# Conv1 on raw channel-major x with the scaling behind it, and the normalised input only as seeds in conv3's banks

## The edit

The host also sends x channel-major (xt). For groups 0 to 3 z is still written, transposed and copied; from group 4 on conv1 reads xt as it is, with weights from which the mean over channels is taken (w1_mid), so that the mean of x drops out. The inverse deviation of each token is written to DRAM and read back broadcast over partitions, and VectorE multiplies conv1's result by it (scale_conv1) into SBUF, from where the window evictions read. z is no longer stored for the residual: x times (inverse + 1) less the scaled mean, which is z + x, is written as seeds into conv3's banks, four tiles by ScalarE and three by VectorE, the bias is added there by two matmuls in every group, and the residual is one pass, max(conv3 + z + x, x). Four feature operations of groups 1 to 11 move from VectorE to GpSimd. The statistics of x and their inverse come one step earlier, tokens are ordered differently over partitions, and the load order of the first steps is written out.

```diff
-BEHIND = 5
-
-
-ACT_TILES, ACT_FIRST, FIRST = 3, 2, 5
+BEHIND = 6
+
+
+ACT_TILES, ACT_FIRST = 2, 3
+ACT_SEEDS = 4
 LAST_FREE = 3
+BY_TRANSPOSE = 4
+TRANSPOSED, BROADCAST = 4, 3
+WHOLE = 3 * P
 
...
+                def load_transposed(g):
+
+                    if g >= TRANSPOSED:
+                        sp.wait_ge(c1_psum, g - TRANSPOSED + 1)
+                    sp.dma_start(xt_sb[:, g % TRANSPOSED], xt[g]).then_inc(xt_loaded[g % TRANSPOSED], 16)
+
+                def write_inverse(g):
+
+                    w = g % RING
+                    sp.wait_ge(ln_steps, N_LN * (g + 1))
+                    halves = rows[g].rearrange("(o i) -> o i", o=NO)
+                    sp.dma_start(halves[:, 0:WHOLE].rearrange("o (p j) -> p o j", j=3),
+                                 rs_sb[:, w, 0, 0:8].rearrange("p (o j) -> p o j", o=NO)[:, :, 0:3]).then_inc(inv_written, 16)
+                    sp.dma_start(halves[:, WHOLE:NH], rs_sb[:, w, 0, 3:4]).then_inc(inv_written, 16)
+
+                def read_inverse(g):
+
+                    s = g % BROADCAST
+                    sp.wait_ge(inv_written, 32 * (g - BY_TRANSPOSE + 1))
+                    if g >= BY_TRANSPOSE + BROADCAST:
+                        sp.wait_ge(u_ready, g - BY_TRANSPOSE - BROADCAST + 1)
+                    halves = rows[g].rearrange("(o i) -> o i", o=NO)
+                    for h in range(2):
+                        sp.dma_start(inv_rows[CM * h:CM * h + CM, s], halves[:, None, :].to_broadcast([NO, HALF, NH])).then_inc(inv_loaded[s], 16)
 
                 def copy_rows(g):
...
+                load(0)
+                load(1)
+                load(2)
+                load(3)
+                load_late(0)
+                load(4)
+                load(5)
+                copy_rows(0)
+                copy_rows(1)
+                load(6)
+                load_transposed(4)
+                copy_rows(2)
+                write_inverse(4)
+                load_transposed(5)
+                read_inverse(4)
+                copy_rows(3)
+                load(7)
+                load_transposed(6)
+                for step in range(FILLED + 2, STEPS):
+                    at(step - 3, GROUPS, write_inverse)
+                    at(step, GROUPS, load)
+                    at(step - 4, GROUPS, copy_rows)
+                    at(step - 3, GROUPS, read_inverse)
+                    at(step - 1, GROUPS, load_transposed)
+                    stores(step - 11)
                 for v in range(RING):
                     sp.wait_ge(out_stored[v], 16 * PAIRS)
...
                 def conv1(g):
 
-
-                    v = g % RING
-                    pe.wait_ge(zt_ready, g + 1)
-                    if g >= 1:
-                        pe.wait_ge(win_ready, 2 * g)
+                    v = g % TRANSPOSED
+                    if g < BY_TRANSPOSE:
+                        pe.wait_ge(zt_ready, g + 1)
+                        if g == 0:
+                            pe.wait_ge(w1_ready, 1)
+                        else:
+                            pe.wait_ge(win_ready, 2 * g)
+                    else:
+                        pe.wait_ge(xt_loaded[v], 16 * (g // TRANSPOSED))
+                        if g == BY_TRANSPOSE:
+                            pe.wait_ge(win_ready, 2 * g)
+                        else:
+                            pe.wait_ge(u_ready, g - BY_TRANSPOSE)
                     if g >= 6:
                         pe.wait_ge(h1_ready, 2 * (g - 6) + 1)
-
-                    shown = min(g - 7, GROUPS - 1)
-                    if shown >= 0:
-                        pe.wait_ge(yt_ready, shown + 1)
                     for h in range(2):
                         for o in range(NO):
                             b = NO * h + o
-                            last = nc.tensor.matmul(p1[32 * b:32 * b + 32, 0:NH].rearrange("p (j a) -> p j a", j=NJ),
-                                                    w1_sb[:, HALF * h:HALF * h + HALF], zt_sb[:, v].rearrange("p j t -> p (j t)")[:, NH * o:NH * o + NH].rearrange("p (j a) -> p j a", j=NJ),
-                                                    start=True, stop=True)
+                            block, weights = slice(32 * b, 32 * b + 32), w1_mid[:, HALF * h:HALF * h + HALF]
+                            if g < BY_TRANSPOSE:
+                                whole = xt_sb[:, v, 4 * P * o:4 * P * o + WHOLE].rearrange("p (j t) -> p t j", j=3)
+                                nc.tensor.matmul(p1[block, 0:WHOLE].rearrange("p (t j) -> p t j", j=3), weights, whole, start=True, stop=True)
+                                last = nc.tensor.matmul(p1[block, WHOLE:NH], weights, xt_sb[:, v, WHOLE + CM * o:WHOLE + CM * o + CM],
+                                                        start=True, stop=True)
+                            else:
+                                last = nc.tensor.matmul(p1[block, 0:NH], weights, xt_sb[:, v, NH * o:NH * o + NH], start=True, stop=True)
...
-                    if g >= BIAS_COPIED:
-                        pe.wait_ge(bias3_ready, g - BIAS_COPIED + 1)
-                    elif g >= 1:
-                        pe.wait_ge(x1_steps, 2 * g - 1)
-                    for o, lo, hi in ((0, 0, 512), (1, 512, NT)) if g < BIAS_COPIED else ():
-                        rows = slice(CM * o, CM * o + CM)
-                        nc.tensor.matmul(p3[:, lo:hi].rearrange("p (j c) -> p j c", c=C), ones_bf[rows],
-                                         bias3[rows, None, :].to_broadcast([CM, (hi - lo) // C, C]), start=True, stop=True, skip_group_check=True)
+                    pe.wait_ge(seeds_act_ready, g + 1)
+                    pe.wait_ge(seeds_dve_ready, g + 1)
+                    for o, lo, hi in ((0, 0, 512), (1, 512, NT)):
+                        part = slice(CM * o, CM * o + CM)
+                        nc.tensor.matmul(p3[:, lo:hi].rearrange("p (j c) -> p j c", c=C), ones_bf[part],
+                                         bias3[part, None, :].to_broadcast([CM, (hi - lo) // C, C]), start=False, stop=True, skip_group_check=True)
                     pe.wait_ge(h2_ready, g + 1)
                     for n in range(NJ // 2 + 1):
                         for o in range(NO):
 
-                            rows = slice(CM * o, CM * o + CM)
-                            j = n + 4 * o if n < NJ // 2 else NJ // 2
-                            lo, hi = max(P * j, NH * o), min(P * (j + 1), NH * (o + 1))
-                            last = nc.tensor.matmul(p3[lo - P * j:hi - P * j, P * j:P * j + P], h2_sb[rows, lo - NH * o:hi - NH * o], w3_sb[rows],
+                            part = slice(CM * o, CM * o + CM)
+                            whole = n < NJ // 2
+                            j = n + 4 * o if whole else NJ // 2
+                            tokens = h2_sb[part, n:WHOLE:3] if whole else h2_sb[part, WHOLE:NH]
+                            to = slice(0, P) if whole else part
+                            last = nc.tensor.matmul(p3[to, P * j:P * j + P], tokens, w3_sb[part],
...
+                    if c == 0 and g < H1_APART:
+                        pe.wait_ge(u_ready, min(g + 6, GROUPS) - BY_TRANSPOSE)
...
+                    src = p1[block, 0:NH] if g < BY_TRANSPOSE else u_sb[block, g % 2]
...
-                def bias_out(g):
-
-                    if g < BIAS_COPIED:
-                        return
-                    act.wait_ge(x1_steps, 2 * g - 1)
-                    nc.scalar.copy(p3[:, 0:NT].rearrange("p (j c) -> p j c", c=C), bias3_wide[:, None, :].to_broadcast([P, NJ, C])).then_inc(bias3_ready, 1)
-
-                def normalise_act(g, part):
+                def normalise_act(g):
 
                     v = g % RING
-                    if part == 0:
-                        act.wait_ge(rs_steps, N_RS * (g + 1))
-                        if g >= RING:
-                            act.wait_ge(x1_steps, 2 * (g - RING + 1))
-                    for j in range(act_tiles(g) - 1) if part == 0 else range(act_tiles(g) - 1, act_tiles(g)):
-                        last = nc.scalar.activation(z_sb[:, v, j], x_sb[:, v, j], ACT.Identity,
+                    act.wait_ge(rs_steps, N_RS * (g + 1))
+                    if g >= 2:
+                        act.wait_ge(zt_psum, g - 1)
+                    for j in range(act_tiles(g)):
+                        last = nc.scalar.activation(z_sb[:, g % 2, j], x_sb[:, v, j], ACT.Identity,
                                                     scale=rs_sb[:, v, 0, j:j + 1], bias=rs_sb[:, v, 1, j:j + 1])
-                    if part == 1:
-                        last.then_inc(z_act_ready, 1)
+                    last.then_inc(z_act_ready, 1)
+
+                def seeds_act(g):
+
+                    v = g % RING
+                    act.wait_ge(rs_steps, N_RS * (g + 1))
+                    if g == 0:
+                        act.wait_ge(p3_marked, 1)
+                    else:
+                        act.wait_ge(x1_steps, g)
+                    for j in range(ACT_SEEDS):
```

(144 more changed lines are left out.)

347 lines of the change are left out of this document (154 added, 193 removed).

## The computation

```python
# x: [32, 56, 56, 128] f32; LN = (v - mean) / sqrt(var + eps) over the 128 channels
z  = LN(x, 1e-6)
h  = relu(bn1(conv1x1(z, w1)))          # 128 -> 64
h  = relu(bn2(conv3x3_grouped(h, w2)))  # 64 -> 64, groups of 2 channels
h  = bn3(conv1x1(h, w3))                # 64 -> 128
x1 = x + relu(h + z)
y  = LN(x1, 1e-5)
# per token: nibbles decoded from y, two small three-layer networks on them,
# their rounded results written back as one-hot additions to y
out = x1 + ffn(y)
```

## Where the time went without the edit

| what | value |
|---|---|
| time, median of 3 runs | 158.18 us |
| span of the profiled execution | 156.0 us |
| TensorE busy | 144.6 us (93%) |
| VectorE busy | 134.7 us (86%) |
| ScalarE busy | 108.5 us (70%) |
| GpSimd busy | 117.1 us (75%) |
| bytes moved | 16.95 MB, queue 1 at 34.7% of 16 engines |
| z tiles on GpSimd (L946) | 60 at 574 ns |
| copy of transposed z (L694) | 14 at 903 ns |
| statistics of two tiles (L1067) | 42 at 418 ns |
| granted TensorE clock, cores | 0.986 to 0.996 |

### Profiler output for the unedited kernel

One profiled execution on the slowest core, in us unless ns is written; L12 is line 12 of the kernel. 1 busy time (PEld: TensorE's weight loads), 2 busy tenths in 40 slices (PEclk: granted clock), 3 DMA queues, 4 the chain that ended last, 5 costly groups with the idle time before them and its releaser, 6 DMA issues.

```text
span 156.0 us, 3989 instructions; the slowest of 8 cores (155.3 to 156.0 us)
## 1 busy us (share of the span) xinstructions
PE 144.6 (93%) x1265; PEld 88.6 (57%) x1265; DVE 134.7 (86%) x493; ACT 108.5 (70%) x223; POOL 117.1 (75%) x287
## 2 busy tenths in 40 slices
PE   7998989997979999999999999999999999998950
PEld 3344444444356584857667584857565656875720
DVE  0589499989999998898989998797979899999881
ACT  3038995558677889798988989798776464565720
POOL 8567748034725999898997999899959999998600
PEclk9999999999999999999999999999999999999997
DMA  4675872234270240626042710235020500230077
GB/s 108 170 220 145 287 184 72 60 118 101 83 178 4 52 120 10 164 118 162 20 84 96 269 35 0 60 118 181 4 52 17 219 4 4 89 152 0 0 295 293
DMA packets 6724, 16.95 MB, mean 109 GB/s; under 512 B 944, under 2 KB 2992, under 8 KB 6704
## 3 DMA queue, kind: packets, MB, share of 16 engines
q1 hardware_dynamic: 6560, 16.56, 34.7%
q10 hardware_dynamic: 144, 0.15, 0.4%
HBM read 7.13 MB, written 6.42 MB: 87 GB/s over the span
## 4 chain that ended last, share of the span: by engine, by line
PE 63%; DVE 16%; DMA 11%; issue 3%; POOL 2%; ACT 2%; SPq 0%; POOLq 0%
PE p L455 16%; DMA xo_sb<-x_dram 11%; PE pm L537 10%; PE p L481 9%; PE p L537 7%; PE pt L411 5%; PE p L430 5%; PE ph L521 5%; PE p L569 3%; DVE stats L1067 2%; POOL z_sb L946 2%; DVE xo_sb L1136 1%; DVE stats L1075 1%; DVE l_sb L1056 1%; PE ph L498 1%
## 5 line engine op out<-in xcount | busy, mean ns | idle before, releaser
L932 POOL TENSOR_SCALAR xo_sb<-xo_sb,rs_sb 128x128 f32<-128x128 f32 x98 | 52.9, 553 | 0.2
L946 POOL TENSOR_SCALAR z_sb<-xo_sb,rs_sb 128x128 f32<-128x128 f32 x60 | 33.7, 574 | 2.7 <-POOL rs_sb L920 2.7
L455 PE MATMUL p<-win,late_sb 128*32 128x448 f32 x336 | 34.3, 539 | 0.1
L758 ACT ACTIVATE h_sb<-ph 123x512 f32<-123x512 f32 (+1 forms) x38 | 19.8, 522 | 6.4 <-PE ph L521 6.1
L708 ACT ACTIVATE win<-p,bn_bias,bn_scale 64x448 f32<-64x448 f32 x28 | 20.2, 722 | 5.1 <-PE p L430 4.0
L916 POOL TENSOR_SCALAR rs_sb<-stats 128x14 f32<-128x14 f32 x19 | 5.0, 263 | 23.2 <-DVE rs_sb L1123 23.0
L455 PEld LDWEIGHTS p<-win,late_sb 128*32 128x32 f32 x336 | 10.8, 109 | 19.1 <-issue 18.9
L537 PE MATMUL pm<-h_sb,late_sb 123*126 123x256 f32 (+1 forms) x108 | 21.3, 336 | 0.0
L1067 DVE BATCH_NORM_STATS2 stats<-xo_sb 128x6 f32<-128x256 f32 x42 | 16.5, 418 | 5.2 <-DMA xo_sb<-x_dram 5.1
L537 PEld LDWEIGHTS pm<-h_sb,late_sb 123*126 123x126 f32 x108 | 17.0, 188 | 3.6 <-issue 2.2
L481 PE MATMUL p<-w_sb,h_sb 64*128 64x128 f32 (+1 forms) x224 | 18.0, 286 | 0.0
(11 more groups left out here) (114 smaller groups left out, 252.9 us busy)
## 6 DMA issues: line engine op xcount, KB each, us to landing
out_dram<-xo_sb SPq DMA_DIRECT2D x14, 448.0 KB, 2.9
xo_sb<-x_dram SPq DMA_DIRECT2D x13, 448.0 KB, 4.0
win<-win SPq DMA_DIRECT2D x24, 114.0 KB, 2.3
late_sb<-late_dram SPq DMA_DIRECT2D x1, 544.0 KB, 7.0
win<-win SPq DMA_DIRECT2D x4, 85.5 KB, 2.2
xo_sb<-x_dram SPq DMA_DIRECT2D x1, 256.0 KB, 4.0
xo_sb<-x_dram SPq DMA_DIRECT2D x1, 192.0 KB, 4.9
early_sb<-early_dram ACTq DMA_DIRECT2D x1, 145.0 KB, 4.2
```

The costliest lines, as they stand in the source:

```text
L455: last = nc.tensor.matmul(p2[32 * b:32 * b + 32, 0:NH].rearrange("p (k a) -> p k a", k=NK), v2_sb[:, h, dx + 1, HALF * o:HALF * o + HALF], ...
L758: nc.scalar.activation(h0_sb[:, c, 0:n], layer0_bank(g, c)[0:UNITS * U0, 0:n], ACT.Relu).then_inc(h0_ready, 1)
L932: last = nc.gpsimd.tensor_scalar(o_sb[:, v, j], o_sb[:, v, j], rs_sb[:, w, 2, NJ + j:NJ + j + 1], rs_sb[:, w, 1, NJ + j:NJ + j + 1], ALU.m ...
L946: last = nc.gpsimd.tensor_scalar(z_sb[:, v, j], x_sb[:, v, j], rs_sb[:, v, 0, j:j + 1], rs_sb[:, v, 1, j:j + 1], ALU.mult, ALU.add)
```

## Measured

Run time went up by 143.2%.

The changed kernel takes 388.16 us (median of 4 runs, 384.58 to 391.36) against 158.31 us for the kernel before: the ratio is 2.432, with a 95% interval of 2.418 to 2.445.

The account below looks back on a forecast made before the run. TensorE was taken as the limit, at 8.89 us a step; with its work down about 5.4 us and a new loop of 8.0 us, steps near 8.5 would save 3.6 us over nine steps: 154.8 us, range 150 to 160.5.

Parts of the forecast that it names:

- the round trip: In the first 50 us, conv1 of group 4 waits for a trip through DRAM; fill should still hardly move.
- The ring that it did see: Once per step, conv3, residual, seeds, statistics, scaling, windows, h2, next conv3: 8.0 us, against 8.4 us that TensorE needs.
- the two windows: Both window evictions in the per-step loop, taken from the profile before: 1.44 us.
- the three seeds on VectorE: Seeds in the per-step loop between residual and statistics, by estimate 0.6 us.
- The four statistics: VectorE statistics in the per-step loop, overlapping a little: 1.4 us.
- the 5.4 us by which its work was to fall: TensorE's own work: 9.2 us of transposes out of ten of fourteen steps, 3.8 us of bias matmuls back in.
- Fill and drain should hardly move: First 50 us hang on loads and VectorE; drain has three more bias pairs, 1.3 us, against feature work taken off VectorE.
- seeds on ScalarE: ScalarE gains four seeds of about 0.49 us and loses three normalising tiles and the copies of z and bias.
- bias matmuls: Two put back into conv3 for nine groups, records 387 and 333 ns: estimated 0.42 us per group, 3.8 in all.
- The strongest way to the other side: VectorE reaches the scaling late, delaying windows and h2; conv3 waits 1 us each step, giving 162 us.

## Review

### Why the prediction was wrong

**Main cause.** The forecast was 154.8 us, faster by 3.4, in a range up to 160.5; the kernel took 388.2 us. The cause is how each group's inverse deviations travel: 384 pieces of 12 and 4 bytes, written to DRAM by two transfers that have landed 24 to 29 us later. With these writes left out and the broadcast reads taking other data of the same shape, everything else as changed, the kernel took 209.3 us, so they cost 179 of the 230 us. Within the pair it is the 128 pieces of 4 bytes, in a transfer whose outermost dimension is 2, that end last: of the 18 updates by which DMA engines report a group's writes, 16 come after 2.3 to 17.0 us and the last two after 21.4 to 29.3, on the slowest core. That the last two are this transfer's is inferred from the counts, 16 and 2, as no run changed it alone.

**The failed step: the round trip had no price per step.** The prediction named the round trip through DRAM once, as something that conv1 of group 4 waits for in the fill, and put the rest of the time down to TensorE and one ring of computing engines. It had a term neither for the landing of the small writes nor for the landing of the broadcast read. Both recur in each of ten groups. SyncE, which works in program order, waits for the writes in front of row copies, loads and stores, and the read's landing reaches the next row copies by way of the scaling and the windows. The chain of the kernel after shows the write alone at 27 us of a 31 us step. The transfers that the page before lists (2.2 to 7.0 us to landing) have none of this form among them, so that no landing could be carried over.

**What the writes cost, in two parts.** With the writes issued but waited for only at the end, and the reads taking other data, the kernel took 328.9 us: 120 us are lost without any wait for them, as packets of 3584 bytes of other transfers took 577 ns in the mean instead of 199. The rest, 59 us, is the wait. With the same pieces to the same places in four transfers whose outermost dimension is 128 or 64 the kernel took 267.0 us. With the pieces sent by as many transfers of the same shape into a row of SBUF, and one transfer of 3584 bytes from there to DRAM, it took 233.4 us, nothing left out. The Trainium skill, page "DMA: Bandwidth & Descriptors", section "Why a DMA increments its semaphore by 16 and not by 1", says that a transfer uses the largest number of DMA engines, up to 16, that divides the slowest dimension (other than 1) of both sides. By that the write of the 12-byte pieces had 16 engines here, the write of the 4-byte pieces 2, and each broadcast read 2. The traces agree: the writes' updates are 16 and 2 per group, and 16 for each of the four transfers in the kernel of 267.0 us, and the 1792-byte packets of the reads start in pairs. The number of pieces per engine sets a good part: the two late engines have 64 more than the others and end 9 to 22 us later, by estimate 0.15 to 0.35 us for each. The destination counts too: with the same pieces spread over the engines in the same way the median landing is 4.6 and 5.1 us into SBUF (for the two sizes of transfer) and 7.5 and 11.1 us into DRAM, and 3584-byte packets take 200 and 296 ns. The same page, section "Specifications", says that below 512 bytes the engine does a read-modify-write. The slower landing in DRAM is compatible with that, but no run here shows that it is the reason.

**A second ring that the prediction did not see.** Without the writes a step still took 14.4 us: row copies, issue of the broadcast read behind them, its landing (8.7 us), scaling, two windows, and the next row copies. With the read issued ahead of the row copies the kernel took 187.3 us instead of 209.3; with the read in transfers whose outermost dimension is 32 it landed in 2.5 us and the kernel took 183.0; with both 182.8. So the two repairs mostly win the same time: the order alone takes off 22 us, the form of the read 26, and both together no more than that.

**The ring that it did see was right in kind and too short.** It gave 8.0 us for conv3, residual, seeds, statistics, scaling, windows, h2 and back, and so steps of 8.5 us. With writes left out and reads repaired, steps are 9.1 to 11.7 us for groups 4 to 11. Mis-sized were the two windows (2.4 us read from SBUF, taken as 1.44), the three seeds on VectorE (1.04 us, taken as 0.6) and conv3 (1.68 us for its 16 matmuls, taken as 1.23 from the kernel before; its weight loads average 256 ns instead of 187). The four statistics were taken too long (1.4 us, measured 1.04). The TensorE work between conv3 and conv1 stands in the ring as well, since conv1 comes behind it in program order, and the prediction left it out; between conv1 and the next conv3 scaling, windows and h2 take 4.0 us, for which TensorE has 3.3 us of work, so that it idles 0.65 us there, and 0.88 a step earlier. The transposes (0.92 us per step) stood in just that stretch, so in these two steps most of what taking them out gave has become waiting. By estimate from the 1.68 and 1.23 us, conv3 alone adds some 6 us of TensorE's time over 14 groups, as much as the 5.4 us by which its work was to fall.

**"Fill and drain should hardly move" was wrong too.** Even in the repaired kernel without writes, the residual of group 4 starts 17 us later than before: four seeds of ScalarE on the chain of every early step, late row copies, and a lower granted clock for TensorE.

**What held, and what did not.** These terms of work held: seeds on ScalarE 0.45 us (said 0.49), residual 1.09 us (1.08), scaling 0.62 us (0.55), bias matmuls with records of 386 and 332 ns (387 and 333). GpSimd fell from 117 to 93 us busy. ScalarE did not fall (108.5 to 111.8 us), because 20 windows at 1.18 us instead of 0.72 gave back 9 us. The strongest way to the other side was named as VectorE being late with the scaling, at 162 us; it was not what happened.

**What stays open.** Of the 25 us between the repaired kernel without writes and the kernel before, the places are read from traces (17 us up to group 4, 9 after it), but no run has isolated the seeds, the windows, conv3's loads, the ten additional loads of 448 KB or the clock. Why a piece of 4 or 12 bytes takes as long as it does to reach DRAM is open too.

### What to carry to other kernels

Price every new transfer by its own form: the number and length of its pieces and its outermost dimension, not its bytes. 3.5 KB in 384 pieces took 27 us here, the last of it for 512 bytes in pieces of 4 on two engines, and slowed transfers that had nothing to do with it. Gather small pieces on the chip and send them to DRAM as one row; give a transfer of many pieces an outermost dimension that spreads them over all DMA engines (the broadcast read landed in 2.5 us instead of 8.7). Then draw the ring that a round trip closes, with the in-order queue of the issuing engine as one of its links, and put issue and landing into the sum once per step. Work taken off the busiest engine pays only if what ends its next wait gets no later.

### What the runs showed of the hardware

- A write of 256 pieces of 12 bytes (outermost dimension 128) and 128 pieces of 4 bytes (outermost dimension 2) to DRAM lands after 24 to 29 us, though each piece's packet record is 9 ns in the median and, in the first group, the 12-byte ones all start within 2 us. The delay is behind the records, in other packets of up to 15 us and in the semaphore: its first 16 updates come by 17.0 us, the last two at 21.4 to 29.3.
- The same pieces in four transfers of outermost dimension 128 or 64 land after 7.7 us in the median (4.8 to 17.2) in DRAM, and after 4.6 and 5.1 us in SBUF; in DRAM they slow 3584-byte packets from 200 to 296 ns in the mean.
- The broadcast read of 128 pieces of 1792 bytes lands after 8.7 us with an outermost dimension of 2 and after 2.5 us with 32.
- The same ScalarE pass over 64x448 floats, read with a step of four elements, takes 722 ns from PSUM and 1178 ns from SBUF.
- Conv3's weight loads of 64x128 floats average 187 ns in the kernel before and 256 ns where the tokens are read in steps of three, both at the full clock; that the step is the reason was not tested.
- VectorE needs 408 ns per seed record of 128x128 floats into PSUM, three of them 1.04 us.
- TensorE's granted clock is at half in parts of every run where TensorE idles for long, and the mean follows the idleness: 0.72 at 388 us, 0.89 at 209, 0.94 at 183, 0.99 in the kernel before.
